# Wq and Wk multiplied ahead of the norm of x, in a fused attention and expert kernel

**Profiler page.** One profiled execution on the slowest core, in us unless ns is written; L12 is line 12 of the kernel. 1 busy time (PEld: TensorE's weight loads), 2 busy tenths in 40 slices (PEclk: granted clock), 3 DMA queues, 4 the chain that ended last, 5 costly groups with the idle time before them and its releaser, 6 DMA issues.

```text
span 116.9 us, 2316 instructions; the slowest of 8 cores (115.8 to 116.9 us)
## 1 busy us (share of the span) xinstructions
PE 108.9 (93%) x819; PEld 104.9 (90%) x819; DVE 84.3 (72%) x216; ACT 68.5 (59%) x152; POOL 47.5 (41%) x60
## 2 busy tenths in 40 slices
PE   5979899799999999999999999999999999999940
PEld 5958799699988999999999999969999999999930
DVE  0532999856678728969985888763896988588892
ACT  4012547995599778987857646322575754544530
POOL 7542506984099899998314216210000000000220
PEclk9999999999999999999999999999999999999999
DMA  2989999999999300000000000000000000000002
GB/s 52 228 230 284 291 323 290 252 254 296 289 331 330 115 8 0 0 0 6 0 0 0 6 0 0 0 0 0 8 0 0 0 0 6 0 0 3 0 0 90
DMA packets 7077, 10.79 MB, mean 92 GB/s; under 512 B 1029, under 2 KB 2970, under 8 KB 7066
## 3 DMA queue, kind: packets, MB, share of 16 engines
q1 hardware_dynamic: 6922, 10.64, 31.9%
q10 hardware_dynamic: 144, 0.02, 0.1%
HBM read 10.39 MB, written 0.26 MB: 91 GB/s over the span
## 4 chain that ended last, share of the span: by engine, by line
PE 72%; DVE 8%; DMA 7%; ACT 4%; issue 3%; POOL 1%; SPq 1%; POOLq 1%; ACTq 0%; DVEq 0%
PE ps L956 50%; DMA y_raw<-ctxT 7%; PE ps L1036 5%; PE ps L1070 4%; PE ps L976 4%; PE ps L1057 3%; PE ps L1074 2%; PE ps L1017 1%; ACT prob L517 1%; ACT sg L583 1%; PE ps L1213 1%; DVE acc L901 1%; DVE yk L660 1%; DVE ps L813 1%; DVE xT_lo L794 1%
## 5 line engine op out<-in xcount | busy, mean ns | idle before, releaser
L455 POOL TENSOR_TENSOR w_lo<-w_raw,w_hi 128x512 fp32r<-128x512 f32 x22 | 27.8, 1293 | 16.5 <-ACT w_hi L494 16.5
L801 DVE SCALAR_TENSOR_TENSOR h_lo<-ps,colp,h_hi 128x256 fp32r<-128x256 f32 x32 | 14.0, 478 | 8.8 <-ACT h_hi L575 8.7
L583 ACT ACTIVATE sg<-ps,colp 128x256 f32<-128x256 f32 x32 | 13.4, 472 | 7.2 <-PE ps L956 7.0
L575 ACT ACTIVATE h_hi<-ps,colp 128x256 fp32r<-128x256 f32 x32 | 13.5, 474 | 7.0 <-PE ps L956 6.6
L956 PE MATMUL ps<-h_hi,w_hi 128*128 128x256 f32 x64 | 16.9, 287 | 0.1
L956 PE MATMUL ps<-xT_hi,w_hi 128*128 128x256 f32 x64 | 17.0, 287 | 0.0
L956 PE MATMUL ps<-xT_hi,w_lo 128*128 128x256 f32 x64 | 16.7, 283 | 0.0
L956 PE MATMUL ps<-h_hi,w_lo 128*128 128x256 f32 x64 | 16.5, 279 | 0.0
L475 POOL TENSOR_TENSOR a_lo<-aa,a_hi 128x256 fp32r<-128x256 f32 x2 | 1.5, 742 | 33.5 <-ACT a_hi L594 33.4
L956 PE MATMUL ps<-w_hi,a_hi 128*128 128x256 f32 x56 | 14.5, 280 | 0.0
L956 PE MATMUL ps<-w_lo,a_hi 128*128 128x256 f32 x56 | 14.4, 280 | 0.0
(11 more groups left out here) (144 smaller groups left out, 240.3 us busy)
## 6 DMA issues: line engine op xcount, KB each, us to landing
w_raw<-w_ffn SPq DMA_DIRECT2D x22, 256.0 KB, 9.6
y_raw<-ctxT SPq DMA_DIRECT2D x3, 400.0 KB, 9.3
wa<-w_att SPq DMA_DIRECT2D x3, 256.0 KB, 7.0
yn_raw<-ctx SPq DMA_DIRECT2D x1, 672.0 KB, 12.9
yn_raw<-ctx SPq DMA_DIRECT2D x1, 576.0 KB, 12.8
y_raw<-ctxT SPq DMA_DIRECT2D x1, 402.0 KB, 11.0
wa<-w_att SPq DMA_DIRECT2D x1, 320.0 KB, 7.0
x_in<-x SPq DMA_DIRECT2D x1, 256.0 KB, 3.3
```

The lines of the kernel that those rows point to most:

```text
L455: nc.gpsimd.tensor_tensor(w_lo[s][:, mat(m)], w_raw[s][:, mat(m)], f(w_hi[s][:, mat(m)]), ALU.subtract).then_inc(w_split_lo[s], 1)
L575: nc.scalar.activation(h_hi[:, n % 2, c, :], ps[:, H_BANKS[n % 3], c * TOK:c * TOK + TOK], ACT.Identity, bias=colp[:, BU + C * k + c:BU + ...
L583: nc.scalar.activation(sg[:, n % 2, c, :], ps[:, G_BANKS[n % 2], c * TOK:c * TOK + TOK], ACT.Silu, bias=colp[:, BG + C * k + c:BG + C * k ...
L801: nc.vector.scalar_tensor_tensor(out=h_lo[:, n % 2, c, :], in0=ps[:, H_BANKS[n % 3], c * TOK:c * TOK + TOK], scalar=colp[:, BU + C * k + c ...
```

**Starting point.**

| what | value |
|---|---|
| time, median of 3 runs | 118.6 us (118.27 to 118.84) |
| the profiled execution, its own time | 118.71 us |
| its span, slowest core | 116.9 us (cores: 115.8 to 116.9 us) |
| mean granted TensorE clock of the cores | 0.989 to 1.000 |
| busy share of the span: TensorE, VectorE, ScalarE, GpSimd | 93%, 72%, 59%, 41% |
| transposes of the normed x start | 6.84 us |
| scores: first pass, then the rest | 12.76 us, 13.66 to 21.06 us |
| first context block lands | 10.62 us |

**Computes.**

```python
def _L0_xattn_ref(x, y, Wq, bq, Wk, bk, Wv, bv, Wo, bo):
    q = jnp.einsum('bqd,de->bqe', x, Wq) + bq
    k = jnp.einsum('bkc,ce->bke', y, Wk) + bk
    v = jnp.einsum('bkc,ce->bke', y, Wv) + bv
    scores = jnp.einsum('bqe,bke->bqk', q, k) * scale
    attn = jax.nn.softmax(scores, axis=-1)
    out = jnp.einsum('bqk,bke->bqe', attn, v)
    return jnp.einsum('bqe,ef->bqf', out, Wo) + bo

x = x + jnp.tanh(g_xattn[0]) * _L0_xattn_ref(_layernorm(x, axis=-1), ctx_768, ...)
x = x + jnp.tanh(g_ffn[0]) * _L0_ffn_ref(_layernorm(x, axis=-1), ...)
```

**Modification.**

`wqk` = Wq times the three parts' columns of Wk is computed on TensorE from the raw weights, ahead of the transposes of the normed x, and copied out of PSUM by ScalarE and VectorE. One step, `wqk` times the transposed normed x, then gives z. The query's bias times Wk is formed as one column for each part and added where z is copied out and where its low part is taken. Wq (now transposed on the host) and Wk come in one transfer, the bias columns `cols` come behind it in the queue of SyncE instead of that of ScalarE, and Wv is transferred with the second call and Wo with the third. The low parts of A and B of z are now ahead of the low parts of the first context block on VectorE. The dummy products at the start go from 22 to 17, and in place of two groups of three behind them there is one of two.

```diff
--- before.py
+++ after.py
@@ -64,7 +64,7 @@
 WO = WV + C * D
 WA = WO + C * D
 WARM = 2 * P
-ATT_PARTS = (slice(WQ, WK), slice(WK, WV), slice(WV, WO), slice(WO, WA))
+ATT_PARTS = (slice(WQ, WV), slice(WV, WO), slice(WO, WA))
 
 MAT = C * D
 WMATS = [3, 4] + [3] * (NE - 1)
@@ -89,14 +89,14 @@
 TWO_HI, TWO_LO = 31, 96
 
 
-LN_BANKS, Q_BANKS, Z_BANKS, VO_BANK = (0, 3), (1, 2), (0, 3, 1), 6
+LN_BANKS, QK_BANKS, Z_BANKS, ZB_BANKS, VO_BANK = (0, 3), (1, 2), (0, 3, 1), (4, 5, 6), 6
 SCORE = ((4, 5, 6, 7), (0, 1, 2, 3))
 SCORE_ORDER = [(0, 0), (1, 0), (0, 1), (1, 1), (0, 2), (0, 3), (1, 2), (1, 3)]
 U_BANK, UT_BANK, OUT_BANK = (4, 7), 5, (6, 4)
 H_BANKS, G_BANKS, D_BANKS, R_BANK = (0, 1, 2), (3, 4), (5, 6), 7
 XS_BANKS = (D_BANKS[0], G_BANKS[1])
 
-WARM_START, WARM_GAP, WARM_NORM = 22, 3, 16
+WARM_START, WARM_GAP, WARM_NORM = 17, 3, 16
 
 
 def weight_set(k):
@@ -208,7 +208,8 @@
         u32 = at("u32", [P, TILES, D], F32, place[0])
         ln_xn = sb("ln_xn", [P, TILES, D])
         xn_t = sb("xn_t", [P, C, TOK])
-        q32 = sb("q32", [P, C, TOK])
+        wqk = sb("wqk", [P, C, KW])
+        zb = sb("zb", [P, 3])
         zt = sb("zt", [P, 4, TOK], F32R)
         uT_hi = sb("uT_hi", [P, TILES, C, P], F32R)
         uT_lo = sb("uT_lo", [P, TILES, C, P], F32R)
@@ -291,7 +292,8 @@
         ln_st, ln_ag, ln_var, ln_rs, ln_done, lnT_mm, lnT_act, lnT_dve = (sem(n) for n in (
             "ln_st", "ln_ag", "ln_var", "ln_rs", "ln_done", "lnT_mm", "lnT_act", "lnT_dve"))
 
-        q_mm, q_act, q_dve, z_mm, z_act, z_dve = (sem(n) for n in ("q_mm", "q_act", "q_dve", "z_mm", "z_act", "z_dve"))
+        qk_mm, qk_act, qk_dve, zb_mm, zb_dve, z_mm, z_act, z_dve = (sem(n) for n in (
+            "qk_mm", "qk_act", "qk_dve", "zb_mm", "zb_dve", "z_mm", "z_act", "z_dve"))
         wvo_mm, wvo_sum, wvo_act, wvo_dve = (sem(n) for n in ("wvo_mm", "wvo_sum", "wvo_act", "wvo_dve"))
         s_mm, s_max, s_max4, s_neg, s_exp = (sem(n) for n in ("s_mm", "s_max", "s_max4", "s_neg", "s_exp"))
         t_mm, t_act, t_dve = (sem(n) for n in ("t_mm", "t_act", "t_dve"))
@@ -357,15 +359,15 @@
                 sp.dma_start(y_raw[:, 2 * lo:2 * hi], ctxT[:, 2 * lo:2 * hi]).then_inc(ld_y[b], 16)
 
             attention_weights(0)
-            attention_weights(1)
+            sp.dma_start(colp[:], cols).then_inc(ld_cols, 16)
             context_block(0)
             context_block(1)
             context_block(2)
             context_block(3)
             for h in range(2):
                 sp.dma_start(yn_half(yn_raw[:, :, LO, :], h), yn_half(ctx, h)).then_inc(ld_yn[h], 16)
+            attention_weights(1)
             attention_weights(2)
-            attention_weights(3)
             sp.wait_ge(zeroed, 3)
             sp.dma_start(bo_rows[ONE_HI:ONE_HI + 1, D:C * D], b_o).then_inc(ld_bo, 16)
             sp.dma_start(rowp[:], rows.broadcast_to([P, NROW])).then_inc(ld_rows, 16)
@@ -493,16 +495,16 @@
                 act.wait_ge(ld_w[s][m], 16)
                 nc.scalar.copy(w_hi[s][:, mat(m)], w_raw[s][:, mat(m)]).then_inc(w_split_hi[s], 1)
 
-            nc.scalar.dma_start(colp[:], cols).then_inc(ld_cols, 16)
+            act.wait_ge(qk_mm, 1)
+            nc.scalar.copy(wqk[:, 0, :], ps[:, QK_BANKS[0], 0:KW]).then_inc(qk_act, 1)
             act.wait_ge(lnT_mm, 1)
             nc.scalar.copy(xn_t[:, 0, :], ps[:, LN_BANKS[0], 0:TOK]).then_inc(lnT_act, 1)
-            act.wait_ge(ld_cols, 16)
-            act.wait_ge(q_mm, 1)
-            nc.scalar.activation(q32[:, 0, :], ps[:, Q_BANKS[0], 0:TOK], ACT.Identity, bias=colp[:, BQ:BQ + 1]).then_inc(q_act, 1)
 
             def keys_high(part):
+                act.wait_ge(zb_dve, part + 1)
                 act.wait_ge(z_mm, part + 1)
-                nc.scalar.copy(zt[:, part, :], ps[:, Z_BANKS[part], 0:TOK]).then_inc(z_act, 1)
+                nc.scalar.activation(zt[:, part, :], ps[:, Z_BANKS[part], 0:TOK], ACT.Identity,
+                                     bias=zb[:, part:part + 1]).then_inc(z_act, 1)
 
             keys_high(A)
             keys_high(B)
@@ -664,22 +666,25 @@
                 dve.wait_ge(ln_rs, t + 1)
                 nc.vector.tensor_scalar(ln_xn[:, t, :], x_in[:, t, :], mv[:, 0, t, 0:1], rstd[:, 0, t:t + 1],
                                         ALU.subtract, ALU.mult).then_inc(ln_done, 1)
+            dve.wait_ge(qk_mm, C)
+            nc.vector.tensor_copy(wqk[:, 1, :], ps[:, QK_BANKS[1], 0:KW]).then_inc(qk_dve, 1)
             dve.wait_ge(lnT_mm, C)
             nc.vector.tensor_copy(xn_t[:, 1, :], ps[:, LN_BANKS[1], 0:TOK]).then_inc(lnT_dve, 1)
-            dve.wait_ge(ld_cols, 16)
-            dve.wait_ge(q_mm, C)
-            nc.vector.tensor_scalar(q32[:, 1, :], ps[:, Q_BANKS[1], 0:TOK], colp[:, BQ + 1:BQ + 2], None, ALU.add).then_inc(q_dve, 1)
+            for part in (A, B, E):
+                dve.wait_ge(zb_mm, part + 1)
+                nc.vector.tensor_copy(zb[:, part:part + 1], ps[:, ZB_BANKS[part], 0:1]).then_inc(zb_dve, 1)
 
             def keys_low(part, rows_, column):
                 dve.wait_ge(z_act, part + 1)
-                nc.vector.tensor_tensor(zt[rows_, column, :], ps[rows_, Z_BANKS[part], 0:TOK], f(zt[rows_, part, :]),
-                                        ALU.subtract).then_inc(z_dve, 1)
-
+                nc.vector.scalar_tensor_tensor(out=zt[rows_, column, :], in0=ps[rows_, Z_BANKS[part], 0:TOK],
+                                               scalar=zb[rows_, part:part + 1], in1=f(zt[rows_, part, :]),
+                                               op0=ALU.add, op1=ALU.subtract).then_inc(z_dve, 1)
+
+            keys_low(A, slice(0, P), A_LO)
+            keys_low(B, slice(DR, P), B)
             context_low_a(0)
             dve.wait_ge(one_rows, 1)
             context_low_b(0)
-            keys_low(A, slice(0, P), A_LO)
-            keys_low(B, slice(DR, P), B)
             keys_low(E, slice(ONE_LO, ONE_LO + 1), E)
             for b in (1, 2, 3):
                 context_low_a(b)
@@ -978,6 +983,24 @@
             pe.wait_ge(warm_done, 1)
             keep_warm(WARM_START, SCORE[0][3])
 
+            def key_columns(part):
+                return WK + {A: 0, B: P, E: P + DR}[part]
+
+            def query_bias(part):
+                for c in range(C):
+                    first = key_columns(part) + c * KW
+                    m = nc.tensor.matmul(ps[:, ZB_BANKS[part], 0:1], wa[:, first:first + P], colp[:, BQ + c:BQ + c + 1],
+                                         start=(c == 0), stop=(c == C - 1))
+                m.then_inc(zb_mm, 1)
+
+            pe.wait_ge(ld_wa[0], 16)
+            for e in range(C):
+                for c in range(C):
+                    first = WQ + c * D + e * P
+                    m = nc.tensor.matmul(ps[:, QK_BANKS[e], 0:KW], wa[:, first:first + P], wa[:, WK + c * KW:WK + c * KW + KW],
+                                         start=(c == 0), stop=(c == C - 1))
+                m.then_inc(qk_mm, 1)
+
             pe.wait_ge(ident_done, 1)
             pe.wait_ge(ln_done, TILES)
             for t in range(TILES):
@@ -985,31 +1008,25 @@
                     m = nc.tensor.transpose(ps[:, LN_BANKS[c], t * P:t * P + P], ln_xn[:, t, c * P:c * P + P], ident[:])
                     if t == TILES - 1:
                         m.then_inc(lnT_mm, 1)
-            keep_warm(WARM_GAP, SCORE[0][3])
-
-            pe.wait_ge(ld_wa[0], 16)
-            for e in range(C):
-                for c in range(C):
-                    if e == 0:
-                        pe.wait_ge(lnT_act if c == 0 else lnT_dve, 1)
-                    start = WQ + c * D + e * P
-                    m = nc.tensor.matmul(ps[:, Q_BANKS[e], 0:TOK], wa[:, start:start + P], xn_t[:, c, :],
-                                         start=(c == 0), stop=(c == C - 1))
-                m.then_inc(q_mm, 1)
-            keep_warm(WARM_GAP, SCORE[0][3])
-
-            pe.wait_ge(ld_wa[1], 16)
+            pe.wait_ge(ld_cols, 16)
+            query_bias(A)
+            keep_warm(2, SCORE[0][3])
+
             for part in (A, B, E):
                 for c in range(C):
-                    pe.wait_ge(q_act if c == 0 else q_dve, 1)
-                    start = WK + c * KW + {A: 0, B: P, E: P + DR}[part]
-                    m = nc.tensor.matmul(ps[:, Z_BANKS[part], 0:TOK], wa[:, start:start + P], q32[:, c, :],
+                    if part == A:
+                        pe.wait_ge(qk_act if c == 0 else qk_dve, 1)
+                        pe.wait_ge(lnT_act if c == 0 else lnT_dve, 1)
+                    first = key_columns(part) - WK
+                    m = nc.tensor.matmul(ps[:, Z_BANKS[part], 0:TOK], wqk[:, c, first:first + P], xn_t[:, c, :],
                                          start=(c == 0), stop=(c == C - 1))
                 m.then_inc(z_mm, 1)
+                if part != A:
+                    query_bias(part)
 
             def value_weights():
+                pe.wait_ge(ld_wa[1], 16)
                 pe.wait_ge(ld_wa[2], 16)
```

(3 more changed lines are left out.)

**After the run.** The edit cost 5.1% of the run time.

The changed kernel takes 125.17 us (median of 6 runs, 124.8 to 125.57), the kernel before beside it 119.03 us (118.27 to 119.67). The ratio is 1.0513 with a 95% interval of 1.0471 to 1.0554: 6.1 us slower, outside the range that was forecast. In some executions, of the kernel before as well, the cores of a die show a lower clock and take up to 12 us longer; the times in this document are medians without them.

What follows compares the result with a forecast made beforehand. The prediction took the stretch from first load to first exponent to decide: the exponent gains 0.42 us, some tenths more may come from less waiting behind it, so 118.6 - 0.6 = 118.0 us, range 117.3 to 119.5.

Steps and rivals of the forecast that it cites:

- The step that failed first: the landing: Joint transfer of Wq and Wk, issued 0.47 us earlier, expected to land near 5.6 to 6 us; break-even near 7.3 us.
- The second step: TensorE, landing to keys: product about 2.0 us, transposes 0.5 us, copies 0.45 us; keys start 2.95 us after landing, near 8.9 us.
- its strongest rival: Joint transfer lands at 8.2 us, keys at 11.15 us, exponent 0.9 us later: 119.5 us; slower by over 0.5%: chance 0.28.
- The third step: VectorE before the first exponent: low parts of z done before the first context block, maxima reached about 0.95 us earlier.
- The time before the first exponent decides: The stretch from first load to first exponent decides; exponent gains 0.42 us, as the second row split holds ScalarE to 19.83 us.

**Why the prediction was wrong.**

**The main cause.** The change puts a product that needs Wk in front of everything else on TensorE, and Wk lands last. On the slowest core the joint transfer of Wq and Wk landed at 8.51 us. TensorE, with 17 dummy products instead of 22, was idle for 3.7 us, its granted clock fell from 1.00 to 0.50, and the product took 4.64 us instead of 2.42 us. The kernel went from 119.03 us to 125.17 us. With the product fed from Wq alone, which landed at 4.5 to 5.6 us (Wk is left out of this kernel's product), and every instruction of the same size and in the same order, it took 119.72 us, so 5.4 us hang on the late operands and the clock together. The clock's own part is measured by keeping TensorE busy until about the landing: 32 dummy products instead of 17 gave 122.95 us, 2.2 us less (2.8 us less in the span of the slowest core), with the product at 2.42 us again.

**The step that failed first: the landing.** The prediction added the rates of the loads, found nearly all of x, Wq and Wk moved by 5.5 us, and expected the joint transfer "near 5.6 to 6 us". It came 5.5 to 7.3 us after its issue, that is at 6.7 to 8.5 us depending on the core. The row that should have counted was the measured landing of Wk before, 8.65 us, which the prediction named and set aside: bytes moved by the load engines as a whole do not say when the last of one transfer is there. On the slowest core of the changed kernel the rates pass the 0.85 MB of x, Wq and Wk at 6.25 us, with the context's loads counted among them, and the product waited until 8.55 us. The Trainium skill, "DMA: Bandwidth & Descriptors", section "Why a DMA increments its semaphore by 16 and not by 1", says it in one sentence: "only the full 16 means 'all data landed'". By that rule the wait ends with the slowest of the engines that carry the transfer; the trace agrees in that the product waited 2.3 us longer than the bytes alone would have it, though which engine came last isn't shown.

**The second step: the keys start 2.95 us after the landing.** At full clock it was 3.4 us. Little of the difference is the bias column ahead of the keys: without the bias columns it was still 3.30 us, since the product held TensorE for 2.26 us, not 2.0 us, and transposes and copy took 1.04 us, not 0.95 us. On the slowest core it was 6.3 us, since product, transposes and bias column all ran slow. The prediction priced a late landing, its strongest rival, at 119.5 us, with the keys at 11.15 us for a landing at 8.2 us; they started at 14.83 us for one at 8.51 us. It left the idle clock out of that price: it does not mention the dummy products, and so not what 17 of them, ending at 4.8 to 5.2 us, would leave until then. The Trainium skill, "TensorE: Matmul & The Clock Gate", Part 1, states that "the default state is throttled, and activity releases the throttle"; the trace agrees on the slowest core, with 1.00 while the dummies ran and 0.50 from 8 us to 14 us.

**The third step: VectorE would reach the maxima 0.95 us earlier.** It would not have, even with an early landing. The prediction had the low parts of the keys done before the first context block, which landed at 10.62 us. But the change copies all three bias columns ahead of the low parts, so VectorE waits until the last product of the keys is done (18.41 us on the slowest core, 3.6 us behind the keys' start), and then has the low parts of the keys and of all four context blocks still before it. With keys at 8.9 us that is a start at 12.5 us, by the same 3.6 us. From the keys' start to the first exponent the changed kernel took 11.75 us on every core, where the kernel before took 10.03 us on its slowest and 9.4 us on four others. Moving only these instructions so that the first context block fills the wait brought 11.75 down to 10.39 us, and the kernel to 123.16 us, 2.0 us less, of which 1.4 us are this and the rest an earlier start of the keys in that run. With the early operands the keys started at 8.10 to 9.39 us, close to the 8.9 us that the prediction had given, and the kernel was still 1.1% slower than before: the forecast of 118.0 us failed also without its error on the landing.

**What it did not price: the bias columns.** Each is four weight loads and four products of one column, about 0.36 us on TensorE, and the last one adds a hop through VectorE and ScalarE at the end of the keys. With the dummies and VectorE's order both mended the kernel took 121.15 us, and with the query's bias left out besides 119.82 us. Of these 1.3 us the traces give 0.8 us to the bias columns, and the rest lies outside the cores' spans.

**What held.** The time before the first exponent decides and the rest follows unchanged: 96.65 us before and 96.72 us after. The joint transfer in itself is free: alone, in the kernel before, it gave 118.55 us beside 118.52 us.

In one account, by the span of the slowest core: 123.35 us for the change, 120.6 us with 32 dummies, 118.8 us with VectorE's order as well, 117.9 us without the bias columns as well, and 116.5 us for the kernel before beside it. That is 2.8 us for the clock, 1.8 us for the order on VectorE, 0.9 us for the bias columns, and 1.4 us for the later start of the keys, which is what remains and was not taken away alone. The steps add up by their making, each being the difference to the next kernel; they come to 6.9 us, where 6.1 us of time were measured beside the change's own kernel before, whose executions ranged from 118.27 to 119.67 us.

**What to carry to other kernels.**

Take the landing of a load from the row of the transfer that lands last on the slowest core, never from the bytes that the load engines have moved; a product that is moved in front must not need a later load than the work that it replaces. When a wait opens on TensorE, price it twice, once for the wait and once for the work behind it at half clock, and look at the dummy products that covered it. When a small copy is put ahead of an engine's queue, ask what it waits for: everything behind it waits as well.

**What the runs showed of the hardware.**

One load lands at very different times on the eight cores of one execution: the joint transfer of 576 KB took 5.5 to 7.3 us from its issue. In the other runs with this transfer it was 4.1 to 7.7 us. On the slowest core the 256 KB of x, issued 0.44 us ahead of it, had taken 2.9 us.

With 17 dummy products at the start, a wait of under 2 us may or may not be followed by slow products. In the changed kernel, cores 0 and 7 waited 1.68 and 1.67 us and ran the product in 2.42 us; core 2 waited 1.58 us and needed 3.85 us. With only VectorE's order changed, core 5 waited 0.88 us and needed 4.64 us, core 1 waited 0.92 us and needed 2.42 us. Here are core 2 of the changed kernel and core 5 of that one:

```profile
6.76 3.85 PE L1000 MATMUL ps<-wa 128*128 128x320 f32 x8 [1.58 <-DMA wa<-w_att]
6.06 4.64 PE L1003 MATMUL ps<-wa 128*128 128x320 f32 x8 [0.88 <-DMA wa<-w_att]
```

The granted clock of their stretches reads 1.00 throughout. With 32 dummy products, in three runs on eight cores each, the product never took more than 2.42 us, with waits of up to 1.61 us in front of it. With early operands the slowest core needed 3.45 us right behind the dummy products, also at a granted clock of 1.00, and its weight loads (min, median and max ns) were at the slow pace of the other cases:

```profile
L1001 PEld LDWEIGHTS ps<-wa x8: 190/330/337, 4.8 to 7.7; 128*128 128x128 f32 x8
```

So the column of the granted clock misses some slow stretches, and the time of the weight loads, 190 or about 330 ns, is the better witness: wherever the product was fast, their median was 190 ns, and where it took 3.8 us or more, 333 to 338 ns. What slowed that core stays open.
